# Final layer norm in groups of two pairs, with one power and one shift for eight tiles

### What does this kernel compute?

```python
def layernorm(x, w, b):
    mu = jnp.mean(x, axis=-1, keepdims=True)
    var = jnp.mean(jnp.square(x - mu), axis=-1, keepdims=True)
    return (x - mu) * jax.lax.rsqrt(var + EPS) * w + b
...
return layernorm(h, norm_w, norm_b)
h = jnp.concatenate([jnp.broadcast_to(cls_tok, (h.shape[0], 1, h.shape[2])), h], axis=1)
h = h + _L0_attn_ref(_layernorm(h, axis=-1), ...)
```

### Which lines change?

Statistics, epsilon, power and shift are made for a group of two pairs (eight tiles) at a time, in buffers of their own; normalisation, weight and bias stay by pairs, and the order of the steps on each engine is a new one.

```diff
+        fbnst = sb("fbnst", [TT, 2, 8, 6])
+        fmv = sb("fmv", [TT, 2, 8, 2])
+        fve = sb("fve", [TT, 2, 8])
+        frstd = sb("frstd", [TT, 2, 8])
+        fshift = sb("fshift", [TT, 2, 8])
+        half8 = sb("half8", [TT, 8])
...
+            def last_inv_std(q, b):
+                pool.wait_ge(fin_var_eps, START + q + 1)
+                pool.wait_ge(w_pl, 1)
+                pool.wait_ge(fin_normed, START + 2 * q - 2)
+                nc.gpsimd.tensor_tensor(frstd[:, b, :], fve[:, b, :], half8[:, :], ALU.pow).then_inc(fin_rstd, 1)
+
-            def last_step(p, b, ok):
+            def last_step(q, b, ok):
                 if ok(1):
-                    last_weight(p + 1, 1 - b)
-                if ok(3):
-                    inv_std(p + 3, 1 - b, fin_var_eps, fin_normed, fin_rstd)
...
+                    last_weight(2 * q + 2, 0)
+                if ok(2):
+                    last_inv_std(q + 2, b)
+                if ok(1):
+                    last_weight(2 * q + 3, 1)
...
-            def last_stats(p, b):
-                for t in range(4):
-                    last = nc.vector.bn_stats(bnst[:, b, t, :], H[:, ds(p * 4 + t, 1), :].rearrange("p a d -> p (a d)"))
+            def last_stats(q, b):
+                for t in range(8):
+                    last = nc.vector.bn_stats(fbnst[:, b, t, :], H[:, ds(q * 8 + t, 1), :].rearrange("p a d -> p (a d)"))
                 last.then_inc(fin_stats, 1)
...
-            def last_step(p, b, ok):
+            def last_step(q, b, ok):
 
                 if ok(0):
-                    last_bias(p, b)
+                    last_bias(2 * q, 0)
+                if ok(2):
+                    last_meanvar(q + 2, b)
+                if ok(1):
+                    last_shift(q + 1, 1 - b)
+                if ok(2):
+                    last_eps(q + 2, b)
+                if ok(0):
+                    last_bias(2 * q + 1, 1)
                 if ok(3):
-                    last_meanvar(p + 3, 1 - b)
-                if ok(2):
-                    last_shift(p + 2, b)
-                if ok(3):
-                    last_eps(p + 3, 1 - b)
-                if ok(4):
-                    last_stats(p + 4, b)
+                    last_stats(q + 3, 1 - b)
...
-            def last_norm(p, b):
+            def last_norm(q, b, i):
 
-                act.wait_ge(fin_shift, START + p + 1)
-                act.wait_ge(fin_done, START + p - 1)
+                if i == 0:
+                    act.wait_ge(fin_shift, START + q + 1)
+                act.wait_ge(fin_done, START + 2 * q + i - 1)
```

More of the change, by code:

```diff
@@ L54, in vit_slice_moe @@
         rstd = sb("rstd", [TT, 2, 4])
-        fshift = sb("fshift", [TT, 2, 4])
+        fbnst = sb("fbnst", [TT, 2, 8, 6])
[4 more added lines that the diff above has]
+        half8 = sb("half8", [TT, 8])
         shift = sb("shift", [TT, 2, 2])
@@ L638, in _ @@
             nc.gpsimd.memset(x1e[:, :, :, DIM:DIM + 1], 1.0)
+            nc.gpsimd.memset(half8[:, :], -0.5)
             nc.gpsimd.memset(onec[:, :], 1.0).then_inc(w_pl, 1)
@@ L649, in last_weight @@
                                         ALU.mult).then_inc(fin_weighted, 1)
-            def last_step(p, b, ok):
-                if ok(1):
-                    last_weight(p + 1, 1 - b)
-                if ok(3):
-                    inv_std(p + 3, 1 - b, fin_var_eps, fin_normed, fin_rstd)
[L656 to L662, removed]
+            def last_inv_std(q, b):
[4 more added lines that the diff above has]
+            def last_step(q, b, ok):
+                if ok(1):
+                    last_weight(2 * q + 2, 0)
[3 more added lines that the diff above has]
+                    last_weight(2 * q + 3, 1)
+            for q in (-2, -1):
+                last_step(q, q % 2, lambda k: q + k >= 0)
+            with pool.Fori(0, NPAIR // 4 - 2) as r:
+                for b in (0, 1):
+                    last_step(2 * r + b, b, lambda k: True)
+            for q in range(NPAIR // 2 - 4, NPAIR // 2):
+                last_step(q, q % 2, lambda k: q + k < NPAIR // 2)
             def slice_step(p, b, A=True):
@@ L1005, in norm_out, with last_meanvar, last_eps, last_shift @@
                 normalise(dst, p, b).then_inc(s_z, 1)
-            def last_stats(p, b):
-                for t in range(4):
-                    last = nc.vector.bn_stats(bnst[:, b, t, :], H[:, ds(p * 4 + t, 1), :].rearrange("p a d -> p (a d)"))
+            def last_stats(q, b):
+                for t in range(8):
+                    last = nc.vector.bn_stats(fbnst[:, b, t, :], H[:, ds(q * 8 + t, 1), :].rearrange("p a d -> p (a d)"))
                 last.then_inc(fin_stats, 1)
-            def last_meanvar(p, b):
-                dve.wait_ge(fin_stats, START + p + 1)
-                dve.wait_ge(fin_shift, START + p - 1)
+            def last_meanvar(q, b):
+                dve.wait_ge(fin_stats, START + q + 1)
+                dve.wait_ge(fin_shift, START + q - 1)
                 nc.vector.memset(spare3[:, b:b + 1], 0.0)
-                for t in range(4):
-                    last = nc.vector.bn_aggr(mv[:, b, t, :], bnst[:, b, t, :])
+                for t in range(8):
+                    last = nc.vector.bn_aggr(fmv[:, b, t, :], fbnst[:, b, t, :])
                 last.then_inc(fin_meanvar, 1)
[L1020 to L1028, removed]
+            def last_eps(q, b):
+                dve.wait_ge(fin_meanvar, START + q + 1)
+                dve.wait_ge(fin_rstd, START + q - 1)
+                nc.vector.tensor_scalar(fve[:, b, :], fmv[:, b, :, 1], EPS, None, ALU.add).then_inc(fin_var_eps, 1)
+            def last_shift(q, b):
+                dve.wait_ge(fin_rstd, START + q + 1)
+                dve.wait_ge(fin_normed, START + 2 * q - 2)
+                nc.vector.scalar_tensor_tensor(out=fshift[:, b, :], in0=fmv[:, b, :, 0], scalar=-1.0, in1=frstd[:, b, :],
                                                op0=ALU.mult, op1=ALU.mult).then_inc(fin_shift, 1)
@@ L1036, in last_bias @@
                                         ALU.add).then_inc(fin_done, 1)
-            def last_step(p, b, ok):
+            def last_step(q, b, ok):
                 if ok(0):
-                    last_bias(p, b)
-                if ok(3):
-                    last_meanvar(p + 3, 1 - b)
-                if ok(2):
-                    last_shift(p + 2, b)
-                if ok(3):
-                    last_eps(p + 3, 1 - b)
-                if ok(4):
-                    last_stats(p + 4, b)
-            for p in range(-4, 0):
-                last_step(p, p % 2, lambda k: p + k >= 0)
-            with dve.Fori(0, NPAIR // 4 - 1) as r:
+                    last_bias(2 * q, 0)
[7 more added lines that the diff above has]
+                    last_bias(2 * q + 1, 1)
+                if ok(3):
+                    last_stats(q + 3, 1 - b)
+            for q in (-3, -2, -1):
+                last_step(q, q % 2, lambda k: q + k >= 0)
+            with dve.Fori(0, NPAIR // 8 - 1) as r:
                 for b in (0, 1):
@@ L1057, in _ @@
             nc.vector.tensor_copy(bxw[:, :, :], bx[:, :].unsqueeze(2).to_broadcast([SD, SH, TT])).then_inc(w_dv, 1)
-            with dve.Fori(NPAIR // 4 - 1, NPAIR // 2 - 2) as r:
+            with dve.Fori(NPAIR // 8 - 1, NPAIR // 4 - 2) as r:
                 for b in (0, 1):
                     last_step(2 * r + b, b, lambda k: True)
-            for p in range(NPAIR - 4, NPAIR):
-                last_step(p, p % 2, lambda k: p + k < NPAIR)
+            for q in range(NPAIR // 2 - 4, NPAIR // 2):
+                last_step(q, q % 2, lambda k: q + k < NPAIR // 2)
             dve.wait_ge(fin_done, START + NPAIR)
@@ L1469, in _ @@
             act.wait_ge(w_pl, 1)
-            def last_norm(p, b):
-                act.wait_ge(fin_shift, START + p + 1)
-                act.wait_ge(fin_done, START + p - 1)
+            def last_norm(q, b, i):
+                if i == 0:
+                    act.wait_ge(fin_shift, START + q + 1)
+                act.wait_ge(fin_done, START + 2 * q + i - 1)
                 for t in range(4):
-                    last = nc.scalar.activation(x1e[:, b, t, 0:DIM], H[:, ds(p * 4 + t, 1), :].rearrange("p a d -> p (a d)"),
-                                                ACT.Identity, bias=fshift[:, b, t:t + 1], scale=rstd[:, b, t:t + 1])
+                    last = nc.scalar.activation(x1e[:, i, t, 0:DIM], H[:, ds(q * 8 + 4 * i + t, 1), :].rearrange("p a d -> p (a d)"),
+                                                ACT.Identity, bias=fshift[:, b, 4 * i + t:4 * i + t + 1],
+                                                scale=frstd[:, b, 4 * i + t:4 * i + t + 1])
                 last.then_inc(fin_normed, 1)
-            with act.Fori(0, NPAIR // 2) as r:
+            with act.Fori(0, NPAIR // 4) as r:
                 for b in (0, 1):
-                    last_norm(2 * r + b, b)
+                    for i in (0, 1):
+                        last_norm(2 * r + b, b, i)
```

### What does the profiler show before the change?

One profiled execution on the slowest core, in us unless ns is written; L12 is line 12 of the kernel. 1 busy time (PEld: TensorE's weight loads), 2 busy tenths in 40 slices (PEclk: granted clock), 3 DMA queues, 4 the chain that ended last, 5 costly groups with the idle time before them and its releaser, 6 DMA issues.

```text
span 6527.7 us, 206765 instructions
## 1 busy us (share of the span) xinstructions
PE 6207.1 (95%) x61266; PEld 5002.7 (77%) x61266; DVE 5362.0 (82%) x17428; ACT 4583.9 (70%) x9664; POOL 2314.3 (35%) x2000
## 2 busy tenths in 40 slices
PE   8999999999999999999999999999999944999989
PEld 8977777777777777877777777777777733888855
DVE  2288888877888888888888877888888788888865
ACT  2277777776777777777777777777777764555564
POOL 0122222255222222632222236222222676555532
PEclk9999999999999999999999999999999976999989
DMA  8744444402444443044444411444444000000002
GB/s 252 248 137 128 128 131 128 127 3 70 128 129 131 128 130 85 0 114 131 128 128 132 128 42 28 134 132 128 128 132 117 0 13 0 0 0 0 0 18 65
DMA packets 561797, 617.08 MB, mean 95 GB/s; under 512 B 86708, under 2 KB 511792, under 8 KB 561648
## 3 DMA queue, kind: packets, MB, share of 16 engines
q1 hardware_dynamic: 561650, 615.31, 33.6%
HBM read 394.32 MB, written 220.60 MB: 94 GB/s over the span
## 4 chain that ended last, share of the span: by engine, by line
PE 91%; issue 3%; DVE 3%; ACT 1%; POOL 1%; POOLq 0%; DVEq 0%; ACTq 0%
PE ps L1686 14%; PE ps L1661 14%; PE ps L1701 13%; PE ps L1849 7%; PE ps L1840 5%; PE ps L1595 4%; PE ps L1727 4%; PE ps L1633 3%; PE ps L1742 3%; PE ps L1628 3%; PE ps L1626 3%; PE ps L2028 2%; PE ps L1926 2%; PE ps L1939 2%; PE ps L1674 1%
## 5 line engine op out<-in xcount | busy, mean ns | idle before, releaser
L1336 ACT ACTIVATE U<-ps 99x396 f32<-99x396 f32 x4096 | 1996.3, 501 | 747.8 <-PE ps L1686 697.5
L808 DVE TENSOR_REDUCE mx<-ps 99x2 f32<-99x394 f32 x4096 | 2205.4, 562 | 225.5 <-PE ps L1661 194.5
L1686 PE MATMUL ps<-QK 112*99 112x198 f32 x8192 | 1575.4, 284 | 10.4 <-ACT QK L1326 6.7
L1661 PE MATMUL ps<-QK 96*99 96x198 f32 x8192 | 1572.9, 284 | 4.5 <-DVE mx L808 4.3
L544 POOL TENSOR_TENSOR arstd<-ave,half 99x4 f32<-99x4 f32 x256 | 260.9, 1019 | 2988.9 <-DVE ave L779 2988.9
L1661 PEld LDWEIGHTS ps<-QK 96*99 96x99 f32 x8192 | 1056.5, 167 | 327.8 <-issue 199.6
L1686 PEld LDWEIGHTS ps<-QK 112*99 112x99 f32 x8192 | 1042.1, 166 | 299.8 <-issue 144.3
L1701 PE MATMUL ps<-U 99*32 99x198 f32 (+1 forms) x16384 | 957.0, 339 | 0.2
L538 POOL TENSOR_TENSOR rstd<-ve,half 99x4 f32<-99x4 f32 x448 | 461.3, 1030 | 673.0 <-DVE ve L741 501.4
L1701 PEld LDWEIGHTS ps<-U 99*32 99x32 f32 (+1 forms) x16384 | 390.9, 109 | 217.9 <-ACT U L1336 2.1
L1849 PE MATMUL ps<-w,U 128*99 128x128 f32 x4096 | 489.7, 273 | 0.0
(11 more groups left out here) (190 smaller groups left out, 11210.6 us busy)
## 6 DMA issues: line engine op xcount, KB each, us to landing
parts_d<-parts SPq DMA_DIRECT2D x256, 792.0 KB, 3.3
QK<-parts_d SPq DMA_DIRECT2D x1536, 99.0 KB, 2.3
QK<-parts_d SPq DMA_DIRECT2D x3072, 49.5 KB, 2.1
U<-in_patches SPq DMA_DIRECT2D x128, 588.0 KB, 4.6
out_h<-H SPq DMA_DIRECT2D x128, 96.0 KB, 1.8
w<-in_fc_w SPq DMA_DIRECT2D x8, 128.0 KB
wqkv<-in_qkv_w SPq DMA_DIRECT2D x4, 192.0 KB
wc<-in_conv_w SPq DMA_DIRECT2D x1, 384.0 KB
```

Of the source, the lines that this page charges most:

```text
L808: nc.vector.reduce_max(mx[:, qt, 2 * t:2 * t + 2], bank(S_BANK + u % 2, TT, W2).rearrange("p (e m) -> p e m", e=2)[:, :, 0:VT], AX.X).then ...
L1336: nc.scalar.activation(PT[:, v, :], bank(T_BANK + v % 2, TT, W2), ACT.Exp, scale=SCALE).then_inc(probs_ready, 1)
L1661: last = nc.tensor.matmul(ps[0:TT, S_BANK + u % 2, e * NT:(e + 1) * NT], QK[0:96, b, t, 0, jj * NT + qt * TT:jj * NT + (qt + 1) * TT], QK[ ...
L1686: last = nc.tensor.matmul(ps[0:TT, T_BANK + v % 2, e * NT:(e + 1) * NT], QK[0:112, sb_, t, 1 + e, sj * NT + kt * TT:sj * NT + (kt + 1) * T ...
```

### How long did it take before?

| what | before |
|---|---|
| time, median of 3 runs | 6530.17 us (6527.98 to 6531.83) |
| the profiled execution's own time | 6529.77 us |
| span of the profile | 6527.7 us |
| PE (TensorE) busy | 6207.1 us (95%) |
| DVE (VectorE) busy | 5362.0 us (82%) |
| ACT (ScalarE) busy | 4583.9 us (70%) |
| POOL (GpSimd) busy | 2314.3 us (35%) |
| granted TensorE clock, mean | 0.975 |
| chain that ended last, PE's share | 91% |
| first and last normalisation of the final norm start at | 5297.7 and 5464.0 us |

### Did it help?

Run time stayed within half a per cent, up by 0.33%.

| | before | changed |
|---|---|---|
| time, median of 8 runs each | 6524.23 us (6521.11 to 6531.83) | 6546.55 us (6544.66 to 6551.67) |
| ratio to before, 95% interval | | 1.0033 (1.0024 to 1.0042) |
| span of the profiled execution | 6527.7 us | 6545.1 us |
| final norm, first statistics to end of last bias addition | 171.80 us | 193.64 us |

The changed kernel is slower by 0.33%, about 22 us (interval 0.24% to 0.42%), and the final norm alone is longer by 193.64 - 171.80 = 21.84 us. The median of the kernel before itself moves by some us between groups of runs: 6530.17 us in its first three, 6524.23 us in all eight, and 6528.16 us in the session of the experiments. So the length of the stage is the steadier measure.

The account below looks back on a forecast made before the run. TensorE bounds the whole span, but a three-engine ring paces the final norm. Plus 3 us for groups, plus 2.5 to 3 at the start, perhaps 1 us hidden: plus 2 to plus 5, so 6534 us, range 6519 to 6543.

Parts of the forecast that it names:

- the ring: Final norm: ScalarE normalises, GpSimd weights, makes a power and weights again, VectorE's shift ends, ScalarE restarts; 5.24 us per two pairs.
- The removed power was no link of the ring: Final norm, GpSimd: if eight columns cost what four cost, the ring keeps its links and 5.24 us a group.
- If the power grows with its columns, to about 1.9 us, the shift slips in during it: Final norm: VectorE's shift would run during GpSimd's longer power, instead of being held by the second weighting.
- about 5.2 and 5.5 us: Final norm: alternating times of successive groups, forecast if the power grows with its columns and the shift slips in.
- plus 3 us: Final norm: forecast addition over thirty-two groups, with groups alternating between about 5.2 and 5.5 us.
- The second bias addition and eight statistics then come late: Final norm, VectorE: with a longer power and the shift during it, this lateness makes groups alternate between about 5.2 and 5.5 us.
- The strongest way to a slower end: Final norm: a longer power also in the ring, 6.1 us a group, 6558 us; slower by over 0.2% had chance 0.10.
- VectorE holds the shift until GpSimd's weighting ends: Final norm: VectorE's tiny shift lasted 1.07 us, ending with GpSimd's weighting; held again if the power's cost stays the same.
- The start costs 2.5 to 3 us: Start of the final norm: first normalisation waits for statistics of eight tiles, twice, where four took 0.87 us.
- VectorE's slack may hide 1 us of weight preparation in mid-stage: Middle of the final norm: VectorE's slack may hide some 1 us of weight preparation.

### Why was the prediction wrong?

The prediction said 6534 us, no change, in a range of 6519 to 6543 us. The kernel took 6546.55 us, 0.33% more than before (interval 0.24% to 0.42%).

**The main cause** is the width of the power. GpSimd's power of eight columns takes 1.64 us where one of four took 1.01 us, and it stands once per group in the ring that sets the pace of the final norm: VectorE's shift, and behind it ScalarE's next normalisation, wait for it. The period of two pairs went from 5.24 to 5.88 us; over 31 periods that is 19.8 of the 21.84 us by which the final norm grew. With the power cut back to four columns (half of the tiles then not normalised), and all else of the change left as it was, the period was 5.25 us and the kernel took 6529.58 us, level with before (ratio 1.0001, interval 0.9991 to 1.0011).

Point by point:

- *A ring through ScalarE, GpSimd and VectorE sets the pace, 5.24 us for two pairs.* Right. The changed kernel has the same ring with the same links, one of them longer.
- *The removed power was no link of the ring, so removing it gains nothing.* Right. With half as many powers, each of the old length, the period was 5.25 us.
- *If the power grows with its columns, to about 1.9 us, the shift slips in during it.* This is the step that failed. That it grows was right, though to 1.64 us. But the shift multiplies by the reciprocal roots that this very power makes, so it can't come before its end. It begins 0.15 us after it; GpSimd has started the next weighting 0.04 us before that end, and the shift then lasts 1.01 us, to the end of that weighting. The prediction had looked only at what could hold the shift, not at what it waits for. From this came the groups of "about 5.2 and 5.5 us" and the "plus 3 us"; measured was 5.88 us in every period but one and plus 19.8 us.
- *The second bias addition and eight statistics then come late.* They held up nothing: VectorE was done with the statistics and idle for 0.89 us before the next period's first bias addition.
- *The strongest way to a slower end: the longer power also sits in the ring, 6.1 us a group, 6558 us.* This is what happened, with 5.88 us because the power was shorter than estimated. (The 6558 us leave out the slower start; with it the sum is near 6560 us.) It was given one chance in ten, but once the power is longer, the shift's wait for it leaves no other way in this order.
- *VectorE holds the shift until GpSimd's weighting ends.* Right, and it is a link worth 0.84 us in each period. When the second weighting was made to wait for the shift, the shift took 0.17 us, the later periods 5.14 us, and the kernel 6526.10 us, level with before (interval 0.9989 to 1.0008).
- *The start costs 2.5 to 3 us, for the statistics of eight tiles, twice.* The mechanism was right, the size a little large: the first normalisation begins 5.03 us after the first statistics instead of 3.00, or 2.03 us more. The 2.67 us more until the third pair is normalised fall in the stated range only because they hold the first of the longer periods too.
- *VectorE's slack may hide 1 us of weight preparation in mid-stage.* It didn't. Both kernels lost about 0.95 us there: a power of GpSimd, begun inside a copy of VectorE, took 1.94 us instead of 1.01 before, and 2.57 us instead of 1.64 now.

The Trainium skill, in "SBUF — State Buffer", section "Who interferes with whom", says that a VectorE instruction with two inputs from SBUF contends with a GpSimd instruction that reads SBUF, and in section "SBUF: two separate sides" that whichever of the two starts first keeps the shared ports for the whole instruction, while the other is blocked. For the shift behind a weighting the trace agrees: 1.01 us instead of 0.14, with both ending together. For a bias addition behind a power the measurement differs: it also has two inputs from SBUF, began 0.20 us into a power of 1.64 us and took its usual 0.69 us. The measurement decides: a weighting of 512 columns held the other engine to its end, and a power of eight columns did not.

### What carries over to other kernels?

When operations of several engines form a ring, merging two of them can shorten it only if both were links. Here one of the two powers was off the ring, and merging moved its work onto it. So list for each short operation both the result that it needs and the instruction on the other engine that may be running when it comes, and measure a merged operation at its new width before trusting that its price is fixed. A short operation that ends each time with a neighbour's long one is probably being held; letting it go first, by one wait on the other engine, gave back about 0.7 us of each 5.88 us here. That only brought the kernel level with the one before (6526.10 and 6528.16 us). The kernel before has the same hold, a shift of 1.07 us that ends with the weighting; no run tried the wait there.

### What did the runs show of the hardware?

- GpSimd's power costs by its columns: 1.01 us for 99x4 and 1.64 us for 99x8 in the same place, 0.16 us for each more column. The weighting, a multiplication of 99x512, takes 1.18 us.
- The hold goes both ways. In the kernel with the power moved ahead of both weightings, a power that started 0.11 us behind VectorE's bias addition took 2.08 us instead of 1.64; one that started 0.23 us ahead of it kept its 1.64 us, and the bias addition its 0.69 us. So a power is held by a bias addition, but does not hold one.
- A weighting is held too: in the kernel whose second weighting waits for the shift, one that started 0.09 us behind a bias addition took 1.64 us instead of 1.18.
- A bias addition that started while GpSimd ran two weightings in a row took 1.53 us instead of 0.69 and ended 0.56 us after the second of them.
